# A two-layer conditional kernel: group 0 taken in pairs, the second layer begun earlier, another order of the last sums

**Profiler page.** How to read it: one execution, slowest core, us unless ns; L and a number is a source line. 1 busy time by engine, 2 the same in 40 slices (tenths; PEclk the granted TensorE clock), 3 DMA queues, 4 the chain that set the end, 5 groups by cost and what they waited for, 6 DMA issues and landing times.

```text
span 112.4 us, 3186 instructions
## 1 busy us (share of the span) xinstructions
PE 97.4 (87%) x768; PEld 90.6 (81%) x768; DVE 69.9 (62%) x269; ACT 66.5 (59%) x194; POOL 65.6 (58%) x134
## 2 busy tenths in 40 slices
PE   4999995289999999999999999998999899999200
PEld 4677694189799989998999899988998899999100
DVE  2060068993640985788477946885679758576672
ACT  2366963137659478866876578576775675756000
POOL 3008909599919199959693969197239818333220
PEclk9999999967999999999999999999999999999985
DMA  3999999998977216673346334533545430030311
GB/s 76 272 310 325 378 415 330 306 367 287 309 198 236 98 51 177 213 214 98 91 121 173 93 95 123 163 96 99 153 127 155 133 99 0 1 92 6 93 47 50
DMA packets 17589, 18.73 MB, mean 167 GB/s; under 512 B 1570, under 2 KB 12834, under 8 KB 17442
## 3 DMA queue, kind: packets, MB, share of 16 engines
q1 hardware_dynamic: 17280, 18.24, 52.8%
q10 hardware_dynamic: 290, 0.27, 1.0%
HBM read 16.40 MB, written 2.10 MB: 165 GB/s over the span
## 4 chain that ended last, share of the span: by engine, by line
PE 73%; DVE 8%; issue 5%; DMA 4%; ACT 3%; POOL 2%; DVEq 1%; SPq 1%; POOLq 0%; ACTq 0%
PE p_hid L399 23%; PE p_out L412 21%; PE p_hi L363 5%; PE p_lo L355 5%; PE p_last L381 5%; DMA tok<-in_x_dram 4%; PE p_t L390 3%; PE p_t L345 3%; DVE n_tok L611 2%; ACT x1T L520 1%; PE p_hid L355 1%; PE p_lo L374 1%; PE p_lo L373 1%; DVE tok L639 1%; PE p_hid L345 1%
## 5 line engine op out<-in xcount | busy, mean ns | idle before, releaser
L526 ACT ACTIVATE hidT<-p_hid,b_hid 128x128 f32<-128x128 f32 x128 | 36.8, 373 | 18.6 <-PE p_hid L399 18.5
L399 PE MATMUL p_hid<-x1T,w_hid 128*128 128x128 f32 x256 | 35.1, 283 | 1.3 <-ACT x1T L520 1.0
L399 PEld LDWEIGHTS p_hid<-x1T,w_hid 128*128 128x128 f32 x256 | 32.5, 198 | 3.7 <-issue 2.4
L412 PE MATMUL p_out<-wo_sb,hidT 128*128 x248 | 32.8, 275 | 0.0
L412 PEld LDWEIGHTS p_out<-wo_sb,hidT 128*128 128x128 f32 x248 | 30.2, 192 | 0.0
L261 POOL TENSOR_TENSOR tok<-tok,b_last 128x128 f32<-128x128 f32 x32 | 13.8, 467 | 7.0 <-DMA b_last<-in_rows_dram 7.0
L611 DVE TENSOR_SCALAR n_tok<-tok,mv,rstd 128x128 f32<-128x128 f32 x32 | 15.1, 531 | 2.0 <-POOL rstd L268 1.8
L632 DVE SCALAR_TENSOR_TENSOR tok<-tok,mv,g_row 128x128 f32<-128x128 f32 x32 | 10.0, 351 | 8.6 <-DVE mv L628 7.6
L280 POOL TENSOR_TENSOR tok<-tok,bo_row 128x128 f32<-128x128 f32 x32 | 14.0, 468 | 0.2 <-POOL tok L272 0.2
L618 DVE TENSOR_TENSOR tok<-p_out,tok 128x256 f32<-128x256 f32 x15 | 6.4, 424 | 10.2 <-PE p_out L412 6.5
L592 DVE TENSOR_TENSOR tok<-p_last,tok 128x512 f32<-128x512 f32 x7 | 4.8, 686 | 11.5 <-PE p_last L381 11.5
(11 more groups left out here) (72 smaller groups left out, 115.3 us busy)
## 6 DMA issues: line engine op xcount, KB each, us to landing
w_hid<-in_wi_dram SPq DMA_DIRECT2D x32, 256.0 KB, 3.4
wo_sb<-in_wo_dram SPq DMA_DIRECT2D x1, 2048.0 KB, 12.2
tok<-in_x_dram SPq DMA_DIRECT2D x7, 256.0 KB, 5.5
out_dram<-tok SPq DMA_DIRECT2D x7, 256.0 KB, 2.4
w_first<-in_w_dram SPq DMA_DIRECT2D x20, 64.0 KB, 3.6
bo_row<-in_rows_dram SPq DMA_DIRECT2D x1, 512.0 KB, 5.9
g_row<-in_rows_dram SPq DMA_DIRECT2D x1, 512.0 KB, 5.4
be_row<-in_rows_dram SPq DMA_DIRECT2D x1, 512.0 KB, 7.3
```

What stands on the lines that cost most here:

```text
L399: mm = nc.tensor.matmul(p_hid[i % 2][:, k, :], w_hid[:, i % SLOTS, k * P:(k + 1) * P], x1T[:, i, :], start=True, stop=True)
L412: mm = nc.tensor.matmul(out_at, hidT[:, i % 2, k, :], flat(wo_sb[:, bass.ds(e, 1), k, :]), start=(k == 0), stop=(k == KI - 1))
L526: nc.scalar.activation(hidT[:, i % 2, k, :], p_hid[i % 2][:, k, :], ACT.Gelu, bias=b_hid[:, bass.ds(e, 1), k]).then_inc(hidT_ready, 1)
```

**Starting point.**

- time, median of 3: 114.1 us (114.02 to 117.1)
- profiled execution: 114.24 us, its span 112.4 us
- busy in the span: PE 97.4 us (87%), PEld 90.6 (81%), DVE 69.9 (62%), ACT 66.5 (59%), POOL 65.6 (58%)
- chain that ended last, by engine: PE 73%, DVE 8%, issue 5%, DMA 4%, ACT 3%, POOL 2%
- moved by DMA: 18.73 MB, mean 167 GB/s

**Computes.**

```
# layer 0, by the tile's branch
nr  = gelu(x @ w1_nr  + b1_nr)  @ w2_nr  + b2_nr                    # c == 0
tsr = gelu(x @ w1_tsr + b1_tsr) @ w2_tsr + b2_tsr                   # c == 1
h   = gelu(gelu(x @ w1_sr + b1_sr) @ w2_sr + b2_sr)                 # w1_sr: 128 x 256
sr  = h @ w3_sr + b3_sr                                             # c == 2
x1  = layernorm(x + out_of_branch, 1e-5) * gamma + beta
# layer 1, by the tile's expert
hid = gelu(x1 @ Wi[e] + bi[e])                                      # Wi[e]: 128 x 512
o   = hid @ Wo[e] + bo[e]
y   = layernorm(o + x1, 1e-12) * gamma1[e] + beta1[e]
```

**Modification.** Group 0 goes through layer 0 in two pairs of tiles instead of four at once, from the copy of the transposed x (ScalarE) over the last product, the sum, the statistics, the inversion and the normalisation to x1T; the first product and its gelus stay whole. The addition of layer 0's beta to the 8 rows of bo moves from GpSimd to VectorE, ahead of group 0's sums. The output weights of tiles 0 to 3 get a tile and transfers of their own (256 KB each, 1 MB in all, moved in addition), and the 2 MB transfer is issued later. `hidden` of tile 0 is written ahead of the last product of group 1, and layer 1 of group 0 is interleaved with groups 1, 2 and 3. Group 7's second transposition comes one group later. At the end VectorE finishes pairs 13 and 14 in another order and loads all four expert indices at the start of a group. Which PSUM buffers groups 0 to 3 use, and the counts of some semaphores, change with it.

```diff
+            def load_wo_early(first, ex):
+                for j, e in enumerate(ex):
+                    sp.dma_start(wo_early[:, first + j:first + j + 1], wo[:, bass.ds(e, 1)]).then_inc(wo_early_loaded[first + j], 16)
...
                 sp.dma_start(tok[:, 2 * k:2 * k + 2, :], token_major(2 * k, 2)).then_inc(x0_loaded[k], 16)
-            load_x(1)
+            sp.dma_start(flat(b_last[:, 0:3, :]), row(rows0, 0, 3 * H)).then_inc(b_last_loaded, 16)
             sp.dma_start(flat(w_mid[:]), w0[:, 7 * H:9 * H]).then_inc(w_mid_loaded, 16)
-            sp.dma_start(flat(b_last[:, 0:3, :]), row(rows0, 0, 3 * H)).then_inc(b_last_loaded, 16)
             load_x(2)
             sp.dma_start(flat(w_last[:, 0:3, :]), w0[:, 4 * H:7 * H]).then_inc(w_last_loaded, 16)
             sp.dma_start(flat(gb0_row[:]), row(rows0, 3 * H, 2 * H)).then_inc(gb0_loaded, 16)
+            sp.dma_start(flat(bo_row[:]), row(rows1, 0, E * H)).then_inc(bo_loaded, 16)
+            sp.wait_ge(idx_ready, 1)
+            ex = load_w_hid(0, 2)
+            sp.dma_start(b_hid[:], b_hid_dram).then_inc(b_hid_loaded, 16)
+            load_wo_early(0, ex)
+            ex = load_w_hid(2, 2)
             load_x(3)
-            sp.dma_start(b_hid[:], b_hid_dram).then_inc(b_hid_loaded, 16)
-            sp.wait_ge(idx_ready, 1)
-            load_w_hid(0, 2)
-            sp.dma_start(flat(bo_row[:]), row(rows1, 0, E * H)).then_inc(bo_loaded, 16)
-            sp.dma_start(wo_sb[:], wo).then_inc(wo_loaded, 16)
+            load_wo_early(2, ex)
             load_w_first(3)
-            load_x(4)
-            load_w_hid(2, 2)
             for k, t in enumerate((g1_row, be1_row)):
                 sp.dma_start(flat(t[:]), row(rows1, (k + 1) * E * H, E * H)).then_inc(rows_loaded, 16)
+            load_x(4)
+            load_w_hid(4, 2)
+            sp.dma_start(wo_sb[:], wo).then_inc(wo_loaded, 16)
+            load_w_hid(6, 2)
             load_w_first(4)
-            load_w_hid(4, 4)
             load_x(5)
...
             add_last_bias(0)
             add_last_bias(1)
             add_last_bias(2)
-            invert_deviation0(0)
+            invert_deviation0_of_pair(0)
+            invert_deviation0_of_pair(1)
             pool.wait_ge(gb0_loaded, 16)
-            pool.wait_ge(bo_loaded, 16)
-            nc.gpsimd.tensor_tensor(out=bo_row[:], in0=bo_row[:], in1=gb0_row[:, 1:2, :].broadcast_to([P, E, H]),
-                                    op=ALU.add).then_inc(bo_ready, 1)
-            invert_deviation0(1)
             residual(0)
             pool.wait_ge(bo_ready, 1)
             add_bo(0)
+            invert_deviation0(1)
+            add_last_bias(3)
+            residual(1)
+            invert_deviation1(0)
             invert_deviation0(2)
-            residual(1)
-            add_last_bias(3)
+            add_bo(1)
             residual(2)
-            invert_deviation1(0)
             for g in range(NG - 1):
...
-                pe.wait_ge(x1T_copied, i // G + 1)
+                pe.wait_ge(x1T_copied, 1 if i < 2 else 2 * (i // G) + 2)
+                if i == 1:
+                    pe.wait_ge(y_ready, 2)
...
+                if i < G:
+                    pe.wait_ge(wo_early_loaded[i], 16)
+                elif i == G:
+                    pe.wait_ge(wo_loaded, 16)
...
             keep_warm(12)
-            transpose_x(0)
+            transpose_x0(0)
+            transpose_x0(1)
             transpose_x(1)
             pe.wait_ge(w_in_loaded, 16)
             first_product(0)
             high_product(0)
             first_product(1)
-            high_product(1)
             c0, br0 = load_branches(0)
             c1, br1 = load_branches(1)
             c2, br2 = load_branches(2)
-            pe.wait_ge(xT_copied, 1)
-            transpose_x(2)
             pe.wait_ge(w_mid_loaded, 16)
             mid_product(0, c0)
-            first_product(2, after_mid=True)
+            transpose_x(2, after_mid=True)
+            high_product(1)
+            pe.wait_ge(w_last_loaded, 16)
+            pe.wait_ge(zeroed, ZEROED)
+            last_product(0, br0)
+            first_product(2)
             high_product(2)
             mid_product(1, c1)
-            pe.wait_ge(w_last_loaded, 16)
-            pe.wait_ge(zeroed, ZEROED)
-            last_product(0, br0, after_mid=True)
-            pe.wait_ge(xT_copied, 3)
-            transpose_x(3)
+            transpose_n0(0, after_mid=True)
+            hidden(0)
+            last_product(1, br1)
+            transpose_n0(1)
+            hidden(1)
+            c3, br3 = load_branches(3)
+            output(0, None)
+            hidden(2)
             mid_product(2, c2)
-            last_product(1, br1, after_mid=True)
+            transpose_x(3, after_mid=True)
+            output(1, None)
             last_product(2, br2)
-            pe.wait_ge(xT_copied, 4)
-            transpose_n(0)
-            pe.wait_ge(y_ready, 2)
-            hidden(0)
-            for g in range(NG):
+            hidden(3)
+            first_product(3)
+            transpose_n(1)
+            output(2, None)
+            high_product(3)
+            pe.wait_ge(x1T_copied, 4)
+            transpose_x(4)
+            mid_product(3, c3)
+            hidden(4, after_mid=True)
+            last_product(3, br3)
+            output(3, None)
+            pe.wait_ge(xT_copied, 10)
+            transpose_n(2)
+            for g in range(1, NG):
                 n = g + LEAD
                 i = g * G
                 _, ex = load_values(pe, "pe_ex", expert_of, i, G, E - 1)
...
                 hidden(i + 1)
                 if n < NG:
                     first_product(n)
...
                 output(i + 1, ex[1])
                 if n < NG:
                     mid_product(n, c)
+                elif n == NG + 1:
+                    pe.wait_ge(x1T_copied, 2 * NG - 2)
+                    transpose_n(NG - 1)
                 hidden(i + 3, after_mid=n < NG)
-                if n - 1 < NG:
+                if n < NG:
...
                     transpose_n(n - 1)
...
             act.dma_start(flat(w_in[:]), w0[:, 0:4 * H]).then_inc(w_in_loaded, 16)
+            act.dma_start(group(tok, 1), x[G:2 * G].rearrange("n s h -> s n h")).then_inc(x_loaded[1], 16)
...
-            copy_xT(0)
+            copy_xT0(0)
+            copy_xT0(1)
             copy_xT(1)
             act.wait_ge(cols0_loaded, 16)
             gelu_lo(0)
             gelu_hi(0)
-            gelu_lo(1)
-            copy_xT(2)
-            gelu_hi(1)
             act.wait_ge(idx_ready, 1)
             act.wait_ge(b_fin_ready, 2)
             gelu_fin(0)
-            gelu_lo(2)
-            gelu_hi(2)
+            copy_xT(2)
+            gelu_lo(1)
+            gelu_hi(1)
+            copy_x1T0(0)
             gelu_fin(1)
-            copy_xT(3)
-            gelu_fin(2)
-            copy_x1T(0)
             act.wait_ge(b_hid_loaded, 16)
             _, ex = load_values(act, "act_ex", expert_of, 0, G, E - 1)
             gelu_hidden(0, ex[0])
-            for g in range(NG):
+            copy_x1T0(1)
+            gelu_lo(2)
+            gelu_hi(2)
+            gelu_hidden(1, ex[1])
+            gelu_fin(2)
+            gelu_hidden(2, ex[2])
+            copy_xT(3)
+            gelu_hidden(3, ex[3])
+            gelu_lo(3)
+            copy_x1T(1)
+            gelu_hi(3)
+            copy_xT(4)
+            _, ex = load_values(act, "act_ex", expert_of, G, G, E - 1)
+            gelu_fin(3)
+            gelu_hidden(4, ex[0])
+            copy_x1T(2)
+            for g in range(1, NG):
                 n = g + LEAD
                 i = g * G
                 gelu_hidden(i + 1, ex[1])
                 if n < NG:
                     gelu_lo(n)
                     gelu_hi(n)
-                if g == 0:
-                    copy_x1T(1)
                 gelu_hidden(i + 2, ex[2])
                 if n + 1 < NG:
                     copy_xT(n + 1)
                 if n < NG:
                     gelu_fin(n)
+                elif n == NG + 1:
+                    copy_x1T(NG - 1)
                 gelu_hidden(i + 3, ex[3])
-                if n - 1 < NG:
+                if n < NG:
                     copy_x1T(n - 1)
...
+            def add_branch0(p):
+                js = slice(2 * p, 2 * p + 2)
+                dve.wait_ge(last_done, p + 1)
+                dve.wait_ge(xb_ready, 2 * p + 2)
+                nc.vector.tensor_tensor(tok[:, js, :], (at_last_0b if p else p_last)[:, js, :], tok[:, js, :], ALU.add).then_inc(y_ready, 1)
+
+            def measure0(p):
+                dve.wait_ge(y_ready, p + 1)
+                for j in (2 * p, 2 * p + 1):
+                    nc.vector.bn_stats(stats0[:, j, :], tok[:, j, :]).then_inc(stats0_ready, 1)
+                dve.wait_ge(stats0_ready, 2 * p + 2)
+                for j in (2 * p, 2 * p + 1):
+                    nc.vector.bn_aggr(mv0[:, 0, j, :], stats0[:, j, :]).then_inc(mv0_ready, 1)
+
+            def norm0_of_pair(p):
```

(141 more changed lines are left out.)

50 lines of the change are left out of this document (23 added, 27 removed).

**Estimate beforehand.** The prediction took TensorE to bound the kernel, idle only around group 0's normalisation and before the tail. Gains of 3.5 + 0.5 + 2.3 = 6.3 us gave 107.8 us, 8 times in 10 between 105.2 and 110.8.

**Outcome.** New time over old: 0.956, so faster.

The changed kernel took 109.72 us, median of 4 (108.44 to 110.29), against 114.06 us; the ratio is 0.956 (95% interval 0.945 to 0.966): faster by 4.4%. Some executions of every kernel here are over 1.5% slower than its fastest one; the medians count all executions and the ratios only the fast ones, each kernel's against those of the kernel before in the same job, so a ratio is not the quotient of two medians. The profiled execution took 109.14 us with a span of 107.0 us, 5.4 us less than before.

What follows compares the result with a forecast made beforehand.

Steps and rivals of the forecast that it cites:

- the tail: Kernel's end: last tile's sum waits less behind loads and centrings, 1.6 us, and pair 13 finishes earlier, 0.7: 2.3 us gained.
- The front: Everything up to hidden of tile 5: that product should come at 34 to 35 us instead of 38.06, 3.5 us gained.
- a hole at 16 to 28 us: TensorE around group 0's normalisation: about 3.9 us of idleness, then first hidden products 1.5 us too long; the change fills it.
- at about 16 us: Forecast start of hidden of tile 0, instead of 22.97 us, with some 3.8 us of layer-0 products still to do.
- several waits of TensorE of half a microsecond or so: In the front, ScalarE then binds: a tile's four gelus take 1.5 us and share it with gelus of groups 1 to 3.
- Group 7's later transposition: In the loop: putting this transposition later gives perhaps 0.5 us.
- The way to slower: Extra 1 MB delays later weights and TensorE's clock stays near 0.64 from 16 to 34 us: 116.3 us; slower 0.03.

**Why the time fell by 4.3 us, and what the prediction had right.**

- **Main cause: the tail.** By the medians the time fell by 4.3 us, and in the two profiled executions the span by 5.4 us: 3.17 us behind the output of tile 29, 1.36 us up to hidden of tile 5, and 0.87 us in the loop between. VectorE's new order of the last sums, with the index loads by group, shortened the way from tile 29's output to the end from 10.89 to 7.72 us. Put alone into the kernel before, it did the same (7.73 us) and took the time to 110.4 us, a ratio of 0.969 (0.956 to 0.983), where the whole change has 0.956 (0.945 to 0.966). The prediction gave the tail 2.3 us; the term was too small by 0.9. The last two tiles' sums start 1.34 us apart instead of 3.27, which is 1.9 us against the 1.6 forecast; the first of them starts 0.85 us sooner behind tile 29's output, against 0.7; and 0.4 us behind the last sum was not in the forecast. How much of it the index loads gave and how much the order was not separated.
- **The front: right in mechanism, oversized.** The prediction saw a hole at 16 to 28 us, with TensorE idle and then at a lowered clock, and expected that filling it would gain 3.5 us at hidden of tile 5; it was 1.36. The hole did close (hidden of tile 0 began 4.9 us earlier, and the clock was 1.00 instead of 0.64 from 24 to 28 us). The step that failed is that hidden of tile 0 would begin "at about 16 us": it was 18.07, because group 1's x landed 1.76 us later in the new order of loads, which the sum did not price. With x alone put back in its place it began at 16.89; with the addition of beta also put behind group 0's normalisation, at 16.40. That last kernel, which also orders group 3 otherwise, brought hidden of tile 5 3.6 us ahead of the kernel before, and took 107.05 us.
- **Luck in the sum.** The prediction's 107.8 us came within 2 us because a tail that was too small and a front that was too large in part cancelled. A front also moves by itself: with the new tail alone, which changes nothing ahead of hidden of tile 0, that came 0.62 us sooner than in the profile before.
- **ScalarE's part.** The prediction expected several waits of TensorE of half a microsecond or so behind ScalarE. They were 1.0 us behind the gelu of group 3's high product, 0.7 us behind group 0's copy to x1T, and 0.2 us at group 3's last product. An order with the high product earlier removed the first.
- **What the beta addition cost on GpSimd.** With the addition on VectorE and the load of bo two transfers earlier, the kernel before took 113.23 us, a ratio of 0.993 (0.987 to 0.999). On GpSimd it had run from 18.04 to 20.38 us, and VectorE's first normalisation from 18.95 to 20.39 us, where the next three took 0.29 us each: about 1.15 us for this one meeting, and the hold was gone with the addition. The Trainium skill, "GPSIMD Engine Reference", section "8. Key points", says that GpSimd shares its interfaces to SBUF with VectorE, and that there is contention with VectorE instructions in a two-port mode or with two inputs in SBUF; the trace agrees that VectorE was held while GpSimd worked, and no run here shows which of the two conditions this normalisation meets.
- **What stays untested.** In the profile of the kernel with that one addition moved, hidden of tile 5 came at 35.40 us, ahead of the whole change (36.70). A kernel with the new tail and that addition moved, but without pairs and without the earlier second layer, was not run. The product of their two ratios, 0.969 x 0.993 = 0.962, is an estimate for it, and lies inside the changed kernel's interval. So the claim that the new front as a whole gained time in the changed kernel is argued and not shown. What is shown is that inside it the pairs count (with the second transposition of group 0 done whole, hidden of tile 5 came 2.35 us later and the span was 2.4 us longer), and that the same front with x back, the addition behind the normalisation and group 3 in the other order gains clearly (0.9325, 0.927 to 0.938).
- **Group 7's later transposition.** 0.5 us was forecast for it and the loop gave 0.87. Alone it made the loop 62.66 us long and gave a ratio of 0.989 (0.984 to 0.994), but the new tail alone, with its fewer index loads, removes the same wait (62.65 us), so in the change it counts once.
- **The way to slower did not come.** It was that the extra 1 MB would hold back later weights while the clock stayed near 0.64. No wait for hidden or output weights shows in the profile, and the clock was 1.00 from 16 to 28 us. A version without the 1 MB, with the 2 MB transfer issued early, had no such wait either; it took 110.8 us.
- **The scatter.** The changed kernel's spans were 106.6 to 108.4 us. Two things that profiles of its relatives show move the time by as much: a fall of the clock behind a wait (1.4 us with x put back), and a start at half speed that lasts longer (hidden of tile 0 1.7 us later without the early output weights). Which of them it was is not shown, since one execution of the changed kernel was traced.

**What to carry to other kernels.**

Price the order of loads when a change reshuffles it: a load that landed 1.8 us later cost 1.2 us of what stood in series behind it, and more once the next obstacle was gone. When the first obstacle goes, look which operand comes last next (here bo, whose addition stood ahead of the sum); an operation that waits for a late load belongs behind the urgent work of its engine. At the end of a kernel count each index load and each operation on the last engine: 3.2 us lay there at no cost to the rest. And where the same work takes longer at the start than later, go by the work, not by a clock that the trace has not recorded yet.

**What the runs showed of the hardware that was not expected.**

- The clock fell behind short waits in some profiles only. With x put back it fell to 0.51 behind waits of 1.6 and 0.7 us (last products 1.59 us instead of 0.89); in the changed kernel it did not fall behind 0.9 and 0.7 us, and with the addition of beta alone moved it did not behind 1.6 and 1.0 us. The Trainium skill, "TensorE: Matmul & The Clock Gate", section "What's actually happening", has two levels, 1.2 and 2.4 GHz; the falls to 0.50 agree.
- Every profile starts at about half speed, before its first record of the clock: the opening twelve transposes took 2.82 us, the same twelve later 1.53 us. In eleven of fourteen profiles the first record of full clock begins at 4.3 to 6.9 us, in three at 10.8 to 13.3 us, and there the first products took 1.71 us instead of 0.89. What decides when it comes stays open; in one of the three x was hardly late (it landed at 6.02 us, and TensorE waited 0.5 us for it).
- Moving a load to another engine's queue did not by itself move its landing: x alone moved to ScalarE's queue landed at 5.81 us instead of 5.73. The Trainium skill, "DMA: Bandwidth & Descriptors", section "Issuing engines are not separate DMA queues", says that transfers started by different engines run on the same 16 DMA engines and interleave there; this run agrees, as far as one load can show it.
